# The experts' down product as two full float32 passes a tile

### What is the reference?

```python
probs = softmax(tok @ gate_w.T)              # tok: 2048 x 256, E = 8
topv, topi = top_k(probs, 2)                 # weights normalised into combine
eg = einsum('td,eid->eti', tok, wg)          # I = 176
eu = einsum('td,eid->eti', tok, wu)
eo = einsum('eti,edi->etd', silu(eg) * eu, wd)
moe_out = einsum('te,etd->td', combine, eo)
```

### What was edited?

The weights wd are loaded as float32 and used as they are; the three copies and three subtractions that split them in the drain are gone. The transposed hidden row is copied out of PSUM once, as float32, by ScalarE, and VectorE's subtraction for it is gone. TensorE's down product is two float32 matmuls a tile, of 88 rows and 256 columns each, where it was six of float32r. Waits that named the remainder now name the copy or the load.

```diff
-        wd_hi = sb("wd_hi", [IC, E, 2, D], F32R, at=W + 32 * KB)
-        wd_lo = sb("wd_lo", [IC, E, 2, D], F32R, at=W + 48 * KB)
-        wd_raw = sb("wd_raw", [IC, E, 2, D], at=W + 48 * KB)
+        wd = sb("wd", [IC, E, 2, D], at=W + 48 * KB)
...
-        ht_hi = sb("ht_hi", [IC, 2, 2 * P], F32R, at=place["cur_lo"][0])
-        ht_lo = sb("ht_lo", [IC, 2, 2 * P], F32R, at=place["cur_lo"][0] + 2 * KB)
+        ht = sb("ht", [IC, 2, 2 * P], at=place["cur_lo"][0])
...
-                for c in {4 * GB + 1: (0,), 4 * GB + 2: (1, 2)}.get(s.u, ()):
-                    act.wait_ge(d_wd, 16)
-                    nc.scalar.activation(wd_hi[:, late_chunk(c)], wd_raw[:, late_chunk(c)], ACT.Copy).then_inc(w_hi4, 1)
...
-            def h_hi3(i):
+            def h_out(i):
 
                 act.wait_ge(e_hp, i + 1)
                 if i >= 2:
                     act.wait_ge(e_dp, i - 1)
-                nc.scalar.activation(ht_hi[:, i % 2], bank[3][0:IC, 0:D], ACT.Copy).then_inc(e_hh, 1)
+                nc.scalar.activation(ht[:, i % 2], bank[3][0:IC, 0:D], ACT.Copy).then_inc(e_hh, 1)
...
-                for c in {4 * GB + 1: (0,), 4 * GB + 2: (1, 2)}.get(s.u, ()):
-                    dve.wait_ge(w_hi4, 2 * E + c + 1)
-                    nc.vector.tensor_tensor(wd_lo[:, late_chunk(c)], wd_raw[:, late_chunk(c)],
-                                            wd_hi[:, late_chunk(c)].bitcast(F32), ALU.subtract).then_inc(w_lo4, 1)
...
-            def h_lo3(i):
-
-                dve.wait_ge(e_hh, i + 1)
-                if i >= 2:
-                    dve.wait_ge(e_dp, i - 1)
-                nc.vector.tensor_tensor(ht_lo[:, i % 2], bank[3][0:IC, 0:D],
-                                        ht_hi[:, i % 2].bitcast(F32), ALU.subtract).then_inc(e_hl, 1)
...
                 if i == 0:
                     pe.wait_ge(g_ex, NG * 4 * GB)
                 else:
-                    pe.wait_ge(e_hl, i)
+                    pe.wait_ge(e_hh, i)
...
                 if i == 0:
-                    pe.wait_ge(w_lo4, E + 3)
+                    pe.wait_ge(d_wd, 16)
                     pe.wait_ge(g_qt, NG * 4 * GB)
...
-                pe.wait_ge(e_hl, i + 1)
+                pe.wait_ge(e_hh, i + 1)
                 if i >= 2:
                     pe.wait_ge(e_o, i - 1)
                 for c in range(2):
-                    hi, lo = (w[:, bass.ds(e, 1), c].rearrange("p a n -> p (a n)") for w in (wd_hi, wd_lo))
-                    cs = slice(c * P, (c + 1) * P)
-                    for j, (l, r) in enumerate(split_products(ht_hi[:, i % 2, cs], ht_lo[:, i % 2, cs], hi, lo)):
-                        last = pe.matmul(bank[4 + i % 2][:, 0:D], l, r, start=(c == 0 and j == 0),
-                                         stop=(c == 1 and j == 2))
+                    last = pe.matmul(bank[4 + i % 2][:, 0:D], ht[:, i % 2, c * P:(c + 1) * P],
+                                     wd[:, bass.ds(e, 1), c].rearrange("p a n -> p (a n)"), start=(c == 0), stop=(c == 1))
                 last.then_inc(e_dp, 1)
```

More of the change, by code:

```diff
@@ L314, in program @@
         w_hi4, w_lo4 = sem("w_hi4"), sem("w_lo4")
-        e_xp, e_xh, e_xl, e_gu, e_sg, e_h, e_hp, e_hh, e_hl, e_dp, e_o = (
-            sem(f"e_{x}") for x in ("xp", "xh", "xl", "gu", "sg", "h", "hp", "hh", "hl", "dp", "o"))
+        e_xp, e_xh, e_xl, e_gu, e_sg, e_h, e_hp, e_hh, e_dp, e_o = (
+            sem(f"e_{x}") for x in ("xp", "xh", "xl", "gu", "sg", "h", "hp", "hh", "dp", "o"))
         t_lp, t_lt, t_ltp, t_ex, t_v0, t_v, t_cb = (
@@ L382, in program @@
         BIASED = GB * NG
-        def late_chunk(c):
-            return slice(3 * c, min(3 * c + 3, E))
         def pair_part(c, i):
@@ L522, in _ @@
             sp.wait_ge(g_qp, NG * 4 * GB)
-            sp.dma_start(wd_raw[:], ins["wd"]).then_inc(d_wd, 16)
+            sp.dma_start(wd[:], ins["wd"]).then_inc(d_wd, 16)
             for i in range(NX - 1, NT):
@@ L1056, in expert @@
                 if 0 <= i - 2 < NT:
-                    h_hi3(i - 2)
+                    h_out(i - 2)
                 if 0 <= i - 3 < NT:
@@ L1815, in expert @@
                     hidden(i - 1)
-                if 0 <= i - 2 < NT:
-                    h_lo3(i - 2)
                 if i == 6 - TILES:
```

### What does the profiler show before the change?

How to read it: one execution, slowest core, us unless ns; L and a number is a source line. 1 busy time by engine, 2 the same in 40 slices (tenths; PEclk the granted TensorE clock), 3 DMA queues, 4 the chain that set the end, 5 groups by cost and what they waited for, 6 DMA issues and landing times.

```text
span 1205.7 us, 22603 instructions
## 1 busy us (share of the span) xinstructions
PE 1153.0 (96%) x7662; PEld 1022.1 (85%) x7694; DVE 747.3 (62%) x1633; ACT 649.7 (54%) x1842; POOL 508.0 (42%) x566
## 2 busy tenths in 40 slices
PE   8899999999999999999998999999999999976994
PEld 7788999999999999998987888888888888865884
DVE  3566554334543454358777877777777777765667
ACT  4445443444444444555655767666665666763552
POOL 4111131113111311312328766665885678754363
PEclk9899999999999999999999999999999999998997
DMA  9200000000000002023011019900000100223436
GB/s 334 76 1 1 19 1 15 5 1 1 1 19 1 1 1 89 1 106 106 18 35 54 1 34 292 270 2 1 16 22 1 53 24 9 53 65 109 151 104 233
DMA packets 47266, 70.08 MB, mean 58 GB/s; under 512 B 4279, under 2 KB 39355, under 8 KB 46171
## 3 DMA queue, kind: packets, MB, share of 16 engines
q1 hardware_dynamic: 43747, 60.21, 16.3%
q0 software_dynamic: 3408, 8.43, 2.0%
HBM read 40.24 MB, written 29.30 MB: 58 GB/s over the span
## 4 chain that ended last, share of the span: by engine, by line
PE 86%; DVE 4%; issue 2%; SPq 2%; POOL 2%; ACT 2%; DMA 1%; another core or an unknown queue 1%; POOLq 0%; DVEq 0%; ACTq 0%
PE bank L1889 14%; PE bank L1926 11%; PE bank L2079 11%; PE bank L1957 7%; PE bank L2136 7%; PE bank L2227 5%; PE bank L1917 5%; PE bank L1899 5%; PE bank L2162 4%; PE bank L2019 3%; PE bank L2270 2%; PE bank L1907 2%; PE bank L2192 2%; PE bank L2202 2%; PE bank L2301 2%
## 5 line engine op out<-in xcount | busy, mean ns | idle before, releaser
L598 POOL TENSOR_TENSOR p<-p,rinv 128x512 f32<-128x512 f32 x64 | 66.6, 1040 | 410.9 <-DVE rinv L1427 410.9
L945 ACT ACTIVATE p<-bank,nb,rq 128x128 f32<-128x128 f32 x256 | 113.8, 454 | 93.0 <-DVE nb L1648 93.0
L811 ACT ACTIVATE p<-bank,nmax 128x128 f32<-128x128 f32 x256 | 90.5, 366 | 115.5 <-DVE nmax L1415 115.3
L673 POOL TENSOR_TENSOR qr<-qr,rb 128x512 f32<-128x512 f32 x64 | 83.5, 1305 | 75.3 <-DVE rb L1602 74.0
L1423 DVE COPY pt<-bank 128x512 f32<-128x512 f32 x64 | 44.1, 689 | 105.2 <-PE bank L1907 105.2
L1889 PE MATMUL bank<-cur_hi,wqk_hi 128*128 128x512 f32 x256 | 107.7, 421 | 1.0 <-DVE cur_lo L1363 1.0
L1889 PE MATMUL bank<-cur_lo,wqk_hi 128*128 128x512 f32 x256 | 101.0, 394 | 0.0
L1889 PE MATMUL bank<-cur_hi,wqk_lo 128*128 128x512 f32 x256 | 100.9, 394 | 0.0
L820 ACT ACTIVATE o_hi<-bank,bqkv 128x512 fp32r<-128x512 f32 x64 | 44.1, 690 | 101.7 <-PE bank L1917 101.4
L1431 DVE SCALAR_TENSOR_TENSOR o_lo<-bank,bqkv,o_hi 128x512 fp32r<-128x512 f32 x64 | 48.0, 750 | 50.9 <-ACT o_hi L820 50.9
L1926 PE MATMUL bank<-wo_hi,o_hi 128*128 128x256 f32 x256 | 77.5, 303 | 0.3 <-DVE o_lo L1431 0.2
(11 more groups left out here) (282 smaller groups left out, 3737.3 us busy)
## 6 DMA issues: line engine op xcount, KB each, us to landing
token_scratch<-empty SPq DMA_DIRECT2D x1, 17415.0 KB, 65.8
xs<-token_scratch SPq DMA_DIRECT2D x39, 129.0 KB
wqk_raw<-in_wqk SPq DMA_DIRECT2D x8, 512.0 KB, 10.0
gate<-gates_scratch SPq DMA_DIRECT2D x8, 512.0 KB
got_t<-expert_scratch SPq DMA_DIRECT2D x16, 256.0 KB, 3.0
w_raw<-in_w SPq DMA_DIRECT2D x2, 1408.0 KB, 6.0
xres<-in_x SPq DMA_DIRECT2D x4, 512.0 KB, 9.2
wv_raw<-in_wv SPq DMA_DIRECT2D x8, 256.0 KB, 10.0
```

Source lines behind the costliest of these rows:

```text
L598: nc.gpsimd.tensor_tensor(p1[:, h % 2], p1[:, h % 2], rinv[:, h % 2].unsqueeze(2).broadcast_to([P, GB, T]), ALU.mult).then_inc(a_pn, 1)
L673: nc.gpsimd.tensor_tensor(qr[:, s.u % 2], qr[:, s.u % 2], rb[:], ALU.add).then_inc(g_qr, 1)
L811: last = nc.scalar.activation(p1[:, h % 2, b], bank[3][:, b * T:(b + 1) * T], ACT.Exp, bias=nmax[:, h % 2, b:b + 1], accum_out=rsum[:, h % ...
L945: last = nc.scalar.activation(p2[:, (s.u - 3) % 2, j], bank[3][:, j * T:(j + 1) * T], ACT.Exp, scale=rq[:, (s.u - 3) % 4, j:j + 1], bias=n ...
```

### How fast was the old version?

| what | value |
|---|---|
| time, median of 3 runs | 1197.82 us (1197.58 to 1197.83) |
| profiled execution, its own time | 1207.64 us |
| its span in the trace | 1205.7 us |
| PE busy | 1153.0 us (96%) |
| DVE busy | 747.3 us (62%) |
| ACT busy | 649.7 us (54%) |
| POOL busy | 508.0 us (42%) |
| chain that ended last | PE 86%, DVE 4%, issue 2%, SPq 2%, POOL 2%, ACT 2% |

### Faster or slower?

The kernel needs nearly the same time, 0.49% less.

The changed kernel took 1191.97 us (1191.23 to 1192.93, 6 runs) against 1197.7 us before in the same comparison: a ratio of 0.9951, 95% interval 0.9938 to 0.9964, or 5.7 us (0.49%) faster. The profiled execution took 1191.46 us with a span of 1189.5 us. The 10 us that the first profiled execution was longer are not a price of profiling: the second took 1196.42 us, and that of the changed kernel is one of its six times.

The account below looks back on a forecast made before the run. TensorE was taken to bound most of the expert stage. 4.5 us lost to the product against 5.6 gained (drain 4.2, routing 0.5, tail 0.9) made about 1 us faster: 1196.7 us, range 1193.0 to 1200.0.

Parts of the forecast that it names:

- The product's price: Down product, two float32 products for six passes: 3.6 us lost over 24 chain tiles plus 0.9 us in some five others.
- The 0.15 us: Each expert tile: the down product grows by about this much, from 0.71 us to about the 0.88 us of one float32 product.
- 0.9 had been put: Some five tiles outside the 24 on the chain, a few at the low clock: 0.9 us more lost to the product.
- The hidden row's subtraction: Expert stage: VectorE's 0.4 us a tile goes away, gaining 0.5 us in the routing chain and about 0.9 us in the tail.
- The tail: Last tiles: TensorE waited 0.74 and 0.92 us for the hidden row's remainder, of which about 0.9 us goes.
- The routing: Routing chain: the hidden row's remainder leaves it in one or two tiles, gaining 0.5 us.
- The drain: Drain of the attention: without the split of wd, 4.2 us gained, which should reach the expert stage.
- VectorE's 1.76 us on the first chunk of wd: Drain: this remainder delays the row maximum and the softmax, and TensorE idles 3.28 us; without it the maximum starts 2.5 us earlier.
- The 1.2 us for passes at a low clock: Drain, slices after TensorE's idle time: passes would no longer run slow at a reduced granted clock, 1.2 us gained.
- The two later chunks of wd: Drain: they delay the next remainder a little, 0.5 us.
- That the routing of the last group hangs on the drain: From drain to expert stage: routing of the last group waits for this chain, so the drain's 4.2 us should reach the stage.
- The rival that the prediction named: Routing's end set by POOL's sends and scattered-row loads: drain gives only 1.5 us, about 1199.5 us; no chance of its own.

Follow-up runs that it names:

- the first profiled execution: The kernel before, unchanged, profiled ahead of the prediction, with a 6.8 us standstill of ScalarE, VectorE and TensorE: 1207.64 us.
- the second: The kernel before, unchanged, profiled once more, without the 6.8 us standstill: 1196.42 us (1 run).
- a trace with the split in which it stayed at 1.00: The kernel before with TensorE's load of the expert number left out (tile i takes expert i mod 8): 1193.56 us, 0.9968 of before.

### Why was the prediction wrong?

The kernel became 5.7 us faster (1197.7 to 1191.97 us); about 1 us was predicted, 1196.7 us with a range of 1193.0 to 1200.0. The main cause of the gain is work that left the other engines in front of TensorE. With the split of wd (ScalarE's three copies and VectorE's three subtractions) put back into the drain of the attention the changed kernel took 4.2 us longer, with VectorE's subtraction for the hidden row put back in each tile 2.8 us longer, and with both put back, so that only the new down product was left of the change, it was 1.9 us slower than the kernel before (interval 1.0 to 3.4). The sum, 7.0 less 1.9, is 5.1 us; beside these runs the kernel before took 1197.2 us, which makes the gain 5.2.

- The product's price was predicted as 4.5 us: 0.15 us in each of 24 steady tiles, and 0.9 us in other tiles. This step failed: alone, the product cost 1.9 us. The 0.15 us was right (0.87 us against 0.71 for the down product of a tile). The error was to read the step of the tiles as TensorE's matmuls from end to end. 24 tiles took 53.68 us before, 2.24 each, while the matmuls add up to 2.12; the remaining 0.12 us was a gap ahead of the gate and up product. After the change 24 tiles took 54.76 us, 2.28 each, with next to no gap. In the steady stretch, then, the longer product took most of what it added out of that gap, and only 1.1 us of 3.6 were lost; elsewhere the profile of the product alone lost 0.3 us, where 0.9 had been put. The gap came from TensorE's sequencer, which loads the expert's number and computes addresses from it (0.30 us for the load and 0.15 us for the next register operation in each tile): in the kernel before, with a number known beforehand in its place, a tile stepped by 2.12 to 2.14 us and the kernel was 3.7 us faster. With the new product alone, taking the load away left the step at 2.27 us, so the longer products hid it. For the steady stretch the cause is thus shown. For the whole time it is not: with the load left out of both the kernel before and the one with the new product alone, the product cost 3.3 us in the 24 tiles, but the medians of the two lay only 1.7 us apart, and the intervals leave room for anything from nothing to over 4. The trace of the kernel before had a sign of the gap: the gate and up product held the chain for 1.08 us in one tile and 0.97 in the next, and nine waits of 3.4 us in all ahead of it were put down to "issue".
- The hidden row's subtraction was predicted as 1.4 us, 0.5 in the routing and 0.9 in the tail: measured 2.8. This term was mis-sized. The tail was read about rightly: with the subtraction put back, waits of 0.5 and 0.8 us are in TensorE's rows again, and the profile loses 1.2 us between the last tile's transposes and the last send. The routing was under-sized: 2.5 us were lost by the fifteenth tile. VectorE does the last group's ranks, tables and weights between the operations of the tiles, and each turn carried the 0.42 us; the last tables began 1.73 us later with it and took 0.7 us longer. The prediction counted one or two tiles where more were worked on during the routing.
- The drain was predicted as 4.2 us and measured as 4.2, but two of its three terms were wrong and cancelled, which was luck. Right was that VectorE's 1.76 us on the first chunk of wd stood in front of the row maximum, which then came 1.1 instead of 3.7 us after its scores began, that TensorE's wait fell from 3.28 to 0.76 us, and that this is worth 2.5 us. The 1.2 us for passes at a low clock came to nothing: the mean granted clock of the 20 us was 0.91 with the split and 1.00 without it, but in a trace with the split in which it stayed at 1.00 the next output product started 6.32 us after the one behind the idle time, against 6.31 at the low clock, as TensorE then waited for VectorE. The two later chunks of wd, put at 0.5 us, gave about 2.3: their copies (2.30 us on ScalarE) and subtractions (2.80 us on VectorE) stood on the chain in front of that product. That the routing of the last group hangs on the drain was right: without the split its first send came 4.6 us earlier.
- The rival that the prediction named, that GpSimd's sends and the loads of scattered rows set the end of the routing, did not come true: the last group's first send moved by 5.2 us in all, and the transposes of the fifteenth tile by 6.2.

The Trainium skill, "FP8 and Floating Point Precision", section "TensorE Precision Notes", says that a true float32 product takes four passes through the array. The trace agrees in the rate: the two products of 256 columns are four records and hold TensorE for 0.87 us, 0.217 us a record, nearly twice the 0.118 us of one of the six float32r passes (0.71 us). An estimate by that section alone, four passes in place of three at 0.71 us, would be 0.95 us a tile; the trace has 0.87, and it decides.

The Trainium skill, "Perfetto Trace Analysis", section "Sequencer Loop", has a sequencer push engine instructions into a queue and execute control instructions itself. The gap agrees with that: it appears behind six passes of 0.118 us (2.24 us a tile against 2.12 of matmuls) and not behind the longer ones (2.28 against 2.28). How deep that queue is, no run here shows.

### What carries over to other kernels?

Before an engine's step is taken as its work, add up its instructions and compare with the step; a gap of 5% that is spread over tiles and named "issue" can swallow most of a longer instruction's price in that stretch. Before a lower clock is priced, see whether the slow instructions are on the chain: here a wait behind them took up all that they lost. Splitting operands for reduced passes is paid on the other engines, and what counts there is whether the split stands in front of a reduction or a table on a chain: here three copies and three subtractions in the drain and one subtraction of 0.42 us a tile were worth 7 us together, while the float32 product that makes them unnecessary cost 1.9.

### What did the runs show of the hardware?

A load of a register from SBUF on TensorE's sequencer, with the operations behind it, was worth 3.7 us over 39 tiles in the old kernel, although TensorE was 96% busy on the page of the profile. Removing 0.42 us a tile of VectorE from a stage that TensorE bounds moved the end by 2.8 us, all of it before and after the steady stretch, whose 24 tiles took the same 54.8 us with it and without it. After one and the same idle stretch of TensorE, of 3.28 us in the drain, the granted clock fell to the level of 1.2 GHz in five traces of six and stayed at that of 2.4 GHz in the sixth, and the next output product started 6.3 us later either way.
